# Ten tiles instead of eleven in the middle of a routed decoder block, with two half blocks side by side

## Chip, core and metric

One NeuronCore of a Trainium2 chip. The metric is the device time of one execution in microseconds; a kernel's time is the median of its runs. The engines are TensorE (PE), VectorE (DVE), ScalarE (ACT), GpSimd (POOL) and the queue engine SyncE (SP); each works through its own instructions in order, and semaphores order them among each other.

## What is computed

A post-norm decoder layer on 1024 tokens of width 256, in float32:

```python
x = layernorm(x + attention(x))            # 4 sequences of 256; one score matrix for all heads
x = layernorm(x + xattn(x, ids, ctx))      # expert by token id, 4 experts, F = 256
x = layernorm(x + ffn(x, Wr, br, Wg, Wu, Wd))
out = x

def xattn(h, ids, ctx):                    # e = min(clip(id) // 3125, 3)
    y_e = (silu(h @ ctx[e].T) * (h @ ctx[e].T)) @ ctx[e]
    return y_e for the token's e

def ffn(h):                                # top 1 of 4 experts, d_ff = 1024
    p = softmax(h @ Wr + br); e = argmax(p)
    return p[e] * ((silu(h @ Wg[e]) * (h @ Wu[e])) @ Wd[e])
```

## The kernel before

**Three stages.** *Attention* works on four sequences. *The middle* is xattn: tokens are sorted by expert into blocks of 128 rows; a scatter (`scatter1`, POOL, indirect writes to the DRAM array `x1_sorted`) puts every token into its slot, and `sorted_rows` (SP) reads tile after tile back into `rows[:, t]`. Up to eight whole blocks and the partly filled last blocks of four experts fit into T = 11 tiles of 128 rows. *The expert block* is ffn: tokens are scattered again (`scatter2`, to `x2_sorted`), now into regions by expert, and read back (`routed_row`) as T2 = 10 tiles; the tenth, `JOINT` = 9, holds two blocks of at most 64 rows side by side, each with its own expert. The weights come in four quarters of the hidden width; `items` is the list of the 40 pairs (quarter, tile), quarter by quarter.

**The middle, tile t.** `tx` transposes the rows on PE, ACT copies them (`x1copy`), `up` multiplies by the context block of the tile's expert (a register loaded by `ctx_off` from the table `off1` gives its place in `ctx_f`), ACT applies SiLU (`silu`), DVE multiplies (`hidden`), PE transposes (`th`), ACT copies, `down` multiplies back. The loop over i puts `up(i)`, `th(i - 1)` and `down(i - 2)` behind each other. DVE adds the residual and takes moments (`residual`); for the last two tiles (`ADDED_BY_PE`) PE adds the residual by an identity product and ACT evicts the sum (`evict`), whose moments DVE takes (`evicted_stats`, `evicted_moments`). The up and down products carry four extra columns with the router's logits.

**Routing, by group.** `GROUPS` cuts the eleven tiles into (0 to 2), (3, 4), (5, 6), (7, 8), (9, 10). For each group DVE forms the variance (`variances`), POOL raises it to -1/2 (`root2`), DVE makes the shifts (`shifts`), ACT normalises (`norm2`), DVE takes the largest logit and its mask (`choose`, ending in line 1292), PE counts (`rank`), DVE makes slots (`place`), and POOL writes the rows (`scatter2`). The first seven tiles (`ROUTED`) decide the first three tiles of the expert block (`EARLY` = 3): blocks already known to be full. The other tiles need all of them.

**Tables of the expert block.** On DVE: `early_table` and `early_offsets` for tiles 0 to 2; `early_chosen` and `late_tables` count blocks by size and give the rows of tiles 3 to 5 (line 1110 is the running sum, `block_table` compares and sums); `late_offsets` their weights; `last_rows` (inside the loop at i = 1) the rows of tiles 6 to 10, `joint_tables` (i = 3) the experts of the joint tile, `last_offsets` (i = 4) the weights of tiles 6 to 8. SP waits for each (`row_table`) and then issues the row transfers; the joint tile's own weights (`load_w32`) are issued between tile 7's rows and tile 8's.

**The expert block, item j.** `ftx` transposes the rows, ACT makes a high part (`fxhi`), DVE the low part (`fxlo`, line 1381); `fup` is three products per half (lines 563 to 565, high by high, high by low, low by high); ACT `fsilu` (1046), DVE `fhidden` (1453), PE `fth` (846), ACT `fhhi` (1054), DVE `fhlo` (1461), PE `fdown`. The joint tile multiplies in plain float32, each half with its expert's weights in half the array's columns (`fup_joint`, line 825; `fdown_joint`, 836). In the loop `fup(i)`, `fth(i - 1)`, `fdown(i - 2)` follow each other.

**Weights.** A quarter has four chunks, one an expert, of three pieces of 128 x 512. ACT makes the high part of a piece (`split`, line 930), POOL the low part (line 474), both placed beside the items of the quarter before:

```python
share = [0, 1, 2, 1, 2, 1, 2, 1, 2, 0]
```

is the number of pieces beside each tile. SP loads chunk n into a slot when the low parts of the chunk three before are done. A quarter's first product waits for all twelve.

**The end.** In the last quarter DVE finishes a tile (`finish`, `finish_norm`), POOL makes the root (line 478), ACT normalises (`norm_row`, 1059) and POOL writes the rows out (line 552); the root of tile t + 1 stands ahead of the write of tile t.

PE runs products without use (`idle_products`, line 571) where it waits, so that its clock does not fall.

Of the kernel before, what the change touches and what calls it, by code (L numbers as in the profile page):

```python
# [6 lines left out]
ALU = mybir.AluOpType  # L7
ACT = mybir.ActivationFunctionType
AX = mybir.AxisListType
# [12 lines left out]
E = 4  # L22
# [6 lines left out]
T = (TOKENS + E * (P - 1)) // P  # L29
# [20 lines left out]
T2 = T - 1  # L50
JOINT = T2 - 1
# [7 lines left out]
GROUPS = [(0, 3), (3, 5), (5, 7), (7, 9), (9, 11)]  # L59
# [6 lines left out]
def route_kernel(nc, aw, xT_in, x_in, ids_in, wr_in, br_in, ctx_in, ctxn_in, wffn_in, out):  # L66
# [3 lines left out]
    with ExitStack() as ctx:  # L70
# [34 lines left out]
        tile_no = sb("tile_no", [P, T])  # L105
# [4 lines left out]
        tile_no1 = sb("tile_no1", [P, T])  # L110
        ones32 = sb("ones32", [P, 3 * BLOCKS])
# [23 lines left out]
        block_wrap = sb("block_wrap", [P, T])  # L135
        joint_expert = sb("joint_expert", [P, 2], I32)
        flags = sb("flags", [P, 3, BLOCKS])
        count3 = sb("count3", [P, 3, BLOCKS])
# [3 lines left out]
        block_no = sb("block_no", [P, T])  # L142
        past = sb("past", [P, T, E - 1])
        expert = sb("expert", [P, T])
        off1 = sb("off1", [P, T], I32)
        off2 = sb("off2", [P, T], I32)
        row2 = sb("row2", [P, T], I32)
# [13 lines left out]
        has_slot = rows[:, T - 2:T, :].rearrange("p t c -> p (t c)")[:, 0:T * BLOCKS].rearrange("p (t j) -> p t j", t=T)  # L161
# [22 lines left out]
        acc = arena[:, 0:T2 * D].rearrange("p (t d) -> p t d", t=T2)  # L184
        W32 = T2 * D + T * 2 * BLOCKS
        is_slot = arena[:, T2 * D:W32].rearrange("p (t j) -> p t j", t=T)
# [16 lines left out]
        x_joint = arena[:, W32 + 2 * CHUNK:W32 + 2 * CHUNK + D]  # L203
        h_joint = arena[:, W32 + 2 * CHUNK + D:W32 + 2 * CHUNK + D + FQ]
# [24 lines left out]
        d_w32 = sem("d_w32")  # L229
# [78 lines left out]
        share = [0, 1, 2, 1, 2, 1, 2, 1, 2, 0]  # L308
        assert sum(share) == Q_PIECES and len(share) == T2

        def quarter_pieces(q, t):
            a = q * Q_PIECES + sum(share[:t])
            return range(a, a + share[t])

        CONSTS = 25

        items = [(q, t) for q in range(NQ) for t in range(T2)]
# [4 lines left out]
        def _(sp):  # L322
# [66 lines left out]
            for t in range(EARLY, LATE):  # L389
                if t not in r:  # L390
                    r[t] = first_row(t)
                routed_row(t, r[t])
# [1188 lines left out]
```

## Time and profile before

| | us |
|---|---|
| median of three runs | 188.86 (188.37 to 189.16) |
| the profiled execution | 189.77 |
| its span | 186.9 |
| PE busy / weight loads / DVE / POOL / ACT | 169.5 / 127.6 / 126.5 / 101.3 / 98.0 |

The times below are those of the span, in us from its start. The attention stage lasts to about 35 us, the middle to 66, the expert block to 178; the rest are the last writes. The page's chain of waits follows the work that ended last back from the end; the timeline shows every instruction with its start, length, engine, line, operation and, in brackets, the engine's idle time before it and what ended that. Products are pipelined, so the length of one is longer than the distance to the next.

### The profile page before, as it was taken

To read this page: it belongs to the slowest core of one execution; us is meant where nothing else is said; L and a number is where in the kernel's file an instruction comes from. 1 tells how busy PE (TensorE), PEld (TensorE's weight loads), DVE (VectorE), ACT (ScalarE), POOL (GpSimd) and SP (SyncE) were. 2 spreads that over 40 slices of the span, in tenths; PEclk is the share of its full clock that TensorE was granted. 3 is DMA by queue.
4 is the path that set the end of the run, shared out by engine and by line. 5 is a ranking of instruction groups with operands and counts; after the bars stand their busy time and mean duration, and the time that the engine had idled before them with its cause. 6 is when DMAs were issued, how large, how long until landed. Compare 5 with 4: busy or idle time off the path is not lost.

```text
span 186.9 us, 3756 instructions
## 1 busy us (share of the span) xinstructions
PE 169.5 (91%) x944; PEld 127.6 (68%) x944; DVE 126.5 (68%) x411; ACT 98.0 (52%) x252; POOL 101.3 (54%) x127
## 2 busy tenths in 40 slices
PE   7999998899989979799899999999999999999800
PEld 2678766468868736478686788857888677887500
DVE  3489776868778958868544464443699965888740
ACT  3258889345476543357553966652666422344430
POOL 8100766626636646557745097860688810266683
PEclk9999999999999999999999999999999999999975
DMA  5999998347999341236982475455670003511020
GB/s 139 366 339 414 381 381 340 114 129 216 388 321 407 124 122 34 76 91 226 328 298 96 150 315 172 168 168 172 256 249 5 0 0 106 234 55 57 22 81 12
DMA packets 14580, 35.28 MB, mean 189 GB/s; under 512 B 1886, under 2 KB 8416, under 8 KB 14434
## 3 DMA queue, kind: packets, MB, share of 16 engines
q1 hardware_dynamic: 12880, 31.84, 49.1%
q0 software_dynamic: 1392, 3.22, 4.7%
q8 instruction: 9, 0.15, 0.3%
q14 instruction: 9, 0.07, 0.1%
q10 hardware_dynamic: 290, 0.01, 0.1%
HBM read 26.57 MB, written 9.15 MB: 191 GB/s over the span
## 4 chain that ended last, share of the span: by engine, by line
PE 62%; DVE 15%; issue 6%; DMA 6%; POOL 5%; ACT 1%; SPq 1%; POOLq 1%; DVEq 0%; ACTq 0%
PE bank L563 12%; PE bank L565 12%; PE bank L564 11%; PE bank L740 6%; DMA rows<-x_sorted 4%; PE bank L846 4%; PE bank L717 4%; PE bank L825 3%; PE bank L571 3%; POOL rstd L478 2%; DVE stats L1202 2%; DVE buf L1199 2%; POOL out_tokens L552 2%; PE bank L836 2%; DMA x_sorted<-buf,slot 2%
## 5 line engine op out<-in xcount | busy, mean ns | idle before, releaser
L474 POOL TENSOR_TENSOR w_lo<-stage,w_hi 128x512 fp32r<-128x512 f32 x40 | 51.5, 1309 | 32.9 <-ACT w_hi L930 28.0
L1046 ACT ACTIVATE gate<-bank 128x256 f32<-128x256 f32 x40 | 15.4, 385 | 47.3 <-PE bank L565 39.8
L1453 DVE TENSOR_TENSOR hid<-bank,gate 128x256 f32<-128x256 f32 x40 | 17.0, 424 | 29.9 <-ACT gate L1046 29.7
L563 PE MATMUL bank<-w_hi,xr 128*128 x72 | 30.0, 416 | 1.3 <-issue 0.8
L564 PE MATMUL bank<-w_lo,xr 128*128 x72 | 28.4, 394 | 0.0
L565 PE MATMUL bank<-w_hi,xr 128*128 x72 | 28.4, 394 | 0.0
L930 ACT ACTIVATE w_hi<-stage 128x512 fp32r<-128x512 f32 x45 | 26.7, 631 | 1.7 <-DMA stage<-in_w_ffn 1.1
L478 POOL TENSOR_TENSOR rstd<-mv,mhalf 128x1 f32<-128x1 f32 x18 | 10.9, 608 | 28.2 <-DVE mv L1192 27.2
L563 PE MATMUL bank<-w_hi,hT 128*128 x72 | 23.3, 323 | 0.0
L565 PE MATMUL bank<-w_hi,hT 128*128 x72 | 20.3, 281 | 0.0
L564 PE MATMUL bank<-w_lo,hT 128*128 x72 | 20.2, 281 | 0.0
L563 PEld LDWEIGHTS bank<-w_hi,xr 128*128 128x128 f32 x72 | 13.5, 188 | 5.6 <-issue 3.8
L846 PEld LDWEIGHTS bank<-ident,hid 128*128 128x128 f32 x80 | 10.6, 140 | 9.5 <-issue 4.6
L846 PE MATMUL bank<-ident,hid 128*128 128x128 f32 x80 | 15.6, 277 | 1.2 <-issue 0.9
L518 POOL DMA_INDIRECT x_sorted<-buf,slot x11 | 11.1, 1006 | 8.5 <-DVE slot L1301 3.9
L565 PEld LDWEIGHTS bank<-w_hi,xr 128*128 128x128 f32 x72 | 13.5, 188 | 3.1
L1461 DVE TENSOR_TENSOR hT<-bank,hT 128x256 fp32r<-128x256 f32 x36 | 15.0, 416 | 0.3 <-ACT hT L1054 0.3
L564 PEld LDWEIGHTS bank<-w_lo,xr 128*128 128x128 f32 x72 | 13.6, 189 | 1.6
L571 PE MATMUL bank<-ones 128*128 128x512 bf16 x47 | 13.2, 432 | 1.1 <-POOL ones L426 1.1
L563 PEld LDWEIGHTS bank<-w_hi,hT 128*128 128x128 f32 x72 | 13.6, 189 | 0.2 <-issue 0.2
L564 PEld LDWEIGHTS bank<-w_lo,hT 128*128 128x128 f32 x72 | 13.7, 190 | 0.0
L552 POOL DMA_INDIRECT out_tokens<-buf,outidx x10 | 10.3, 1031 | 6.2 <-issue 3.8
(214 smaller groups left out, 349.7 us busy)
## 6 DMA issues: line engine op xcount, KB each, us to landing
stage<-in_w_ffn SPq DMA_DIRECT2D x15, 768.0 KB
arena<-in_w_ffn SPq DMA_DIRECT2D x8, 768.0 KB, 4.9
rows<-x_sorted SPq DMA_DIRECT2D x20, 132.0 KB, 2.7
x_sorted<-xr SPq DMA_DIRECT2D x2, 1056.0 KB, 6.8
x_sorted<-xr SPq DMA_DIRECT2D x1, 1584.0 KB
buf<-in_x_tok SPq DMA_DIRECT2D x1, 1024.0 KB, 10.5
w_hi<-in_ctx SPq DMA_DIRECT2D x1, 1024.0 KB, 11.5
w_hi<-in_ctxT SPq DMA_DIRECT2D x1, 1024.0 KB
```

What stands on the lines that cost most here:

```text
L474: g.tensor_tensor(out=lo, in0=src, in1=hi.bitcast(F32), op=ALU.subtract).then_inc(split_lo, 1)
L478: g.tensor_tensor(out=rstd[:, buf, i:i + 1], in0=mv[:, buf, i, 1:2], in1=mhalf[:, 0:1], op=ALU.pow).then_inc(rstd_ready, 1)
L552: g.indirect_dma_start(out=out, out_offset=bass.IndirectOffsetOnAxis(ap=outidx[:, t:t + 1], axis=0), in_=buf[:, t, 0:D], in_offset=None, b ...
L563: mm(dst, xhi, whi, start=start, stop=False)
L564: mm(dst, xhi, wlo, start=False, stop=False)
L565: return mm(dst, xlo, whi, start=False, stop=stop)
L571: mm(bank[2][:, :].rearrange("p (a b) -> p a b", a=4), ones[:], idle_rhs, start=True, stop=True)
L846: last = tr(fH[j % 2][:, k * P:(k + 1) * P], hid[:, (T + j) % 2, k * P:(k + 1) * P], ident[:])
L930: a(hi, src, ACT.Copy).then_inc(split_hi, 1)
L1046: a(gate[:, (T + j) % 2, :], fA[j % 2][:, 0:FQ], ACT.Silu).then_inc(silu_done, 1)
L1453: v.tensor_tensor(out=hid[:, (T + j) % 2, :], in0=fA[j % 2][:, FQ:2 * FQ], in1=gate[:, (T + j) % 2, :], op=ALU.mult).then_inc(h_done, 1)
L1461: v.tensor_tensor(out=hT[:, j % 2, 1, :], in0=fH[j % 2][:, 0:FQ], in1=hT[:, j % 2, 0, :].bitcast(F32), op=ALU.subtract).then_inc(hlo_done, 1)
```

## The change

The middle runs ten tiles too: of the last blocks, two of at most 64 rows lie side by side in tile 9, in the middle as in the expert block. `T` is 10 in both; `MOST` = 11 stays the number of blocks in the tables.

- *Start.* The tables of the middle get a fourth class (small blocks), which is some more small operations; a block in slot 11 moves half a tile back. The two operations over `has_slot`, the reduction and the offsets `off1` go to the end of the attention stage, and the wait for them (`tables`) from `ctx_router` to just before the first `tx`.
- *Middle.* For tile 9 `up`, `down` and the added residual are pairs of half products; the second context block is copied into `ctx_joint` by a DMA on SP behind `sorted_rows`, which themselves wait for `tables`. `rank(2)` goes behind `down(8)`.
- *Groups.* The last is (7, 8, 9), with 20 idle products ahead of its `rank` instead of 12; `place(1)` comes one tile earlier.
- *Tables of the expert block.* `early_offsets` comes ahead of the last group's choice; `fxlo(0)` and `fxlo(1)` stand behind `place(3)` and the counting; behind them all row tables (`late_rows`, tiles 3 to 5, then 6 to 10); at i = 1 all offsets and the joint tile's experts in one (`late_offsets`). Tile 8's rows are loaded ahead of the joint tile's weights.
- *Low parts.* `share` differs by quarter, and a quarter's first split no longer waits for the joint tile's last product.
- *Last quarter.* The joint tile is the seventh, tiles 6, 7 and 8 follow.

```diff
-T = (TOKENS + E * (P - 1)) // P
+MOST = (TOKENS + E * (P - 1)) // P
+T = MOST - 1
-GROUPS = [(0, 3), (3, 5), (5, 7), (7, 9), (9, 11)]
+GROUPS = [(0, 3), (3, 5), (5, 7), (7, 10)]
...
-        share = [0, 1, 2, 1, 2, 1, 2, 1, 2, 0]
+        share = [[0, 0, 1, 1, 2, 2, 2, 2, 2, 0], [1, 1, 2, 1, 2, 1, 2, 1, 1, 0], [1, 1, 2, 1, 2, 1, 2, 1, 1, 0]]
...
+        in_order = list(range(T))
+        last_order = in_order[:JOINT - 3] + [JOINT] + in_order[JOINT - 3:JOINT]
+        items = [(q, t) for q in range(NQ) for t in (last_order if q == NQ - 1 else in_order)]
...
             sp.wait_ge(d_scat1[1], 16 * (CHUNKS - 2 * SORTED))
+            sp.wait_ge(tables, 1)
             for t in range(EARLY, T):
                 sorted_rows(t)
+            sp.wait_ge(d_ctx, 16)
+            sp.wait_ge(router, 2)
+            joint1 = sp.value_load(off1[0:1, JOINT + 1:MOST], min_val=0, max_val=(E - 1) * DK * CW)
+            sp.dma_start(ctx_joint, ctx_f[:, bass.ds(joint1, DK * CW)]).then_inc(d_joint, 16)
...
-            r = {t: first_row(t) for t in range(EARLY, EARLY + 2)}
+            r = [first_row(t) for t in range(EARLY, LATE)]
             sp.wait_ge(d_scat2[1], 16 * (T - ROUTED))
...
-            for t in range(LATE, JOINT - 1):
+            for t in range(LATE, JOINT):
                 routed_row(t, first_row(t))
...
             load_w32(0)
-            routed_row(JOINT - 1, first_row(JOINT - 1))
...
                 for k in range(DK):
+                    if t == JOINT:
+                        for h in range(2):
+                            r = slice(h * SMALL, (h + 1) * SMALL)
+                            last = mm(pG[t % 2][r, 0:E + D], x[:, k * P + h * SMALL:k * P + (h + 1) * SMALL],
+                                      ctx_f[:, bass.ds(offs[t] + k * CW, E + D)] if h == 0 else ctx_joint[:, k * CW:k * CW + E + D],
+                                      start=k == 0, stop=k == DK - 1, tile_position=(0, h * SMALL))
...
+            pe.wait_ge(tables, 1)
+            ctx_off(0)
             tx(0)
...
+                if 2 <= i:
+                    down(i - 2)
                 if i == 10:
                     rank(2)
-                if 2 <= i:
-                    down(i - 2)
...
-            idle_products(12)
+            idle_products(20)
             rank(3)
             idle_products(6)
...
             ftx(0)
-            rank(4)
...
-                    act.wait_ge(y_done, T + (n // E - 1) * T2)
+                    act.wait_ge(y_done, T + (n // E - 1) * T - 1)
...
             inverse_sums(3)
+            step(v.tensor_tensor(out=has_slot, in0=slot_of[:].unsqueeze(1).broadcast_to([P, MOST, BLOCKS]),
+                                 in1=tile_no1[:].unsqueeze(2).broadcast_to([P, MOST, BLOCKS]), op=ALU.is_equal))
+            step(v.tensor_tensor(out=has_slot, in0=has_slot,
+                                 in1=expert_of[:].unsqueeze(1).broadcast_to([P, MOST, BLOCKS]), op=ALU.mult))
             row_moments(3, 0)
             row_moments(3, 1)
             row_norm(3, 0)
             row_norm(3, 1)
+            step(v.tensor_reduce(out=expert[:], in_=has_slot, axis=AX.X, op=ALU.add))
+            v.scalar_tensor_tensor(out=off1[:], in0=expert[:], scalar=float(DK * CW), in1=ones_f[:, 0:MOST],
+                                   op0=ALU.mult, op1=ALU.mult).then_inc(tables, 1)
...
             early_table()
+            evicted_stats(8)
+            evicted_stats(9)
+            evicted_moments(8)
+            evicted_moments(9)
             variances(3)
+            early_offsets()
             shifts(3)
             choose(3)
             place(3)
+            early_chosen()
+            late_counts()
             fxlo(0)
             fxlo(1)
-            early_chosen()
-            late_tables()
-            late_offsets()
+            late_rows(EARLY, LATE)
+            late_rows(LATE, MOST)
...
-                    joint_tables()
                     fhidden(i)
...
+                    if i == 1:
+                        late_offsets()
...
-                if i == 1:
-                    last_rows()
-                if i == EARLY + 1:
-                    last_offsets()
```

## Rows read from the trace of the kernel before

**Rows 1.** The page: granted clock of PE in 40 equal slices, in tenths.
```profile
PEclk9999999999999999999999999999999999999975
```

**Rows 2.** The chain of waits, in order of time: start, length, what.
```profile
12.05 0.54 DVE rows L1167
...
40.21 2.15 DMA rows<-x_sorted
...
48.54 0.88 PE bank L717 x4
...
50.73 0.88 PE bank L717 x4
```

**Rows 3.** Timeline, attention to middle: start, length, engine, line, operation, idle before.
```profile
32.13 0.48 DVE L1199 SCALAR_TENSOR_TENSOR buf<-bank,rinv,buf 128x256 f32<-128x256 f32 x1 [0.91 <-DVE rinv L1146]
```

**Rows 4.** Timeline, end of the middle to the last group's mask.
```profile
64.82 1.04 PE L740 MATMUL bank<-w_hi 128*128 x4
...
65.70 2.75 PE L571 MATMUL bank<-ones 128*128 128x512 bf16 x12
...
67.00 0.39 ACT L1012 ACTIVATE buf<-bank 128x260 f32<-128x260 f32 x1 [1.79 <-PE bank L740]
...
69.26 0.15 DVE L1274 SCALAR_TENSOR_TENSOR nmr<-mv,buf 128x2 f32<-128x2 f32 x1
...
70.50 0.35 DVE L1283 SCALAR_TENSOR_TENSOR choice<-buf,br_all 128x4 f32<-128x4 f32 x2
...
71.31 0.17 DVE L1292 TENSOR_TENSOR m<-at_max 128x10 bf16<-128x10 f32 x1
```

**Rows 5.** Timeline, the expert block's first tiles.
```profile
72.42 0.50 PE L563 MATMUL bank<-w_hi,xr 128*128 x1
...
73.96 0.29 DVE L1110 TENSOR_TENSOR_SCAN nth_by_size<-ones,by_size 128x64 f32<-128x64 f32 x1
...
76.14 0.42 DVE L1453 TENSOR_TENSOR hid<-bank,gate 128x256 f32<-128x256 f32 x1
...
77.85 0.48 DVE L1306 TENSOR_TENSOR arena<-nth_by_size,tile_no 128x320 f32<-128x320 f32 x1
...
79.82 0.42 DVE L1453 TENSOR_TENSOR hid<-bank,gate 128x256 f32<-128x256 f32 x1
...
82.08 0.50 PE L563 MATMUL bank<-w_hi,xr 128*128 x1 [0.17 <-DVE xr L1381]
```

**Rows 6.** Timeline, products of two half tiles: up, then down.
```profile
97.88 1.94 PE L825 MATMUL bank<-arena 128*64 128x512 f32 x8
...
176.97 1.08 PE L836 MATMUL bank<-arena 128*64 128x256 f32 x8 [0.49 <-DVE arena L1459]
```

**Rows 7.** Timeline, tiles 5 to 7 of the first quarter.
```profile
86.28 0.49 PE L563 MATMUL bank<-w_hi,xr 128*128 x1
...
88.85 0.50 PE L563 MATMUL bank<-w_hi,xr 128*128 x1
...
91.89 0.44 PE L789 MATMUL bank<-ident,rows 128*128 128x128 f32 x2 [0.44 <-DMA rows<-x_sorted]
...
92.73 0.49 PE L563 MATMUL bank<-w_hi,xr 128*128 x1 [0.41 <-issue]
```

**Rows 8.** Timeline, splits of weights and the second quarter's first product.
```profile
96.15 0.63 ACT L930 ACTIVATE w_hi<-stage 128x512 fp32r<-128x512 f32 x1 [1.08 <-DMA stage<-in_w_ffn]
...
100.80 0.50 PE L563 MATMUL bank<-w_hi,xr 128*128 x1
```

**Rows 9.** One line's instructions: POOL's low parts, duration minimum, median, maximum in ns.
```profile
L474 POOL TENSOR_TENSOR w_lo<-stage,w_hi x40: 1264/1292/1490, 43.6 to 149.0; 128x512 fp32r<-128x512 f32 x40
```

**Rows 10.** Waits of PE from 70 us: total, times, longest.
```profile
PE bank L563 <- POOL w_lo L474: 0.2, 1, 0.2
```

**Rows 11.** Timeline, the end: rows written out by POOL.
```profile
176.21 1.04 POOL L552 DMA_INDIRECT out_tokens<-buf,outidx  x1 [1.24 <-ACT buf L1059]
...
183.26 0.97 POOL L552 DMA_INDIRECT out_tokens<-buf,outidx  x1 [0.40 <-issue]
```

More of the change, by code:

```diff
@@ L305, in route_kernel, with pieces_beside @@
         Q_PIECES = E * PIECES
-        share = [0, 1, 2, 1, 2, 1, 2, 1, 2, 0]
[L309 to L317, printed above, removed]
+        share = [[0, 0, 1, 1, 2, 2, 2, 2, 2, 0], [1, 1, 2, 1, 2, 1, 2, 1, 1, 0], [1, 1, 2, 1, 2, 1, 2, 1, 1, 0]]
+        assert all(sum(n) == Q_PIECES and len(n) == T for n in share)
+        def pieces_beside(j):
+            q, n = divmod(j, T)
+            if q == NQ - 1:
+                return range(0)
+            a = (q + 1) * Q_PIECES + sum(share[q][:n])
+            return range(a, a + share[q][n])
+        CONSTS = 26
+        in_order = list(range(T))
+        last_order = in_order[:JOINT - 3] + [JOINT] + in_order[JOINT - 3:JOINT]
+        items = [(q, t) for q in range(NQ) for t in (last_order if q == NQ - 1 else in_order)]
         block = ctx.enter_context(nc.Block())
@@ L1158, in _ @@
             early_chosen()
-            step(v.tensor_tensor(out=by_expert(whole[:]), in0=per_block(pR1[:, 64:64 + E]), in1=ends[:], op=ALU.is_ge))
-            step(v.tensor_tensor(out=by_expert(flags[:, 2, :]), in0=per_block(pR1[:, 64:64 + E]), in1=begins[:],
-                                 op=ALU.is_gt))
+            counts1 = per_block(pR1[:, 64:64 + E])
+            step(v.tensor_tensor(out=by_expert(whole[:]), in0=counts1, in1=ends[:], op=ALU.is_ge))
+            step(v.tensor_tensor(out=by_expert(flags[:, 2, :]), in0=counts1, in1=begins_half[:], op=ALU.is_gt))
@@ L1171, in _ @@
-            step(v.tensor_reduce(out=expert[:], in_=has_slot, axis=AX.X, op=ALU.add))
-            v.scalar_tensor_tensor(out=off1[:], in0=expert[:], scalar=float(DK * CW), in1=ones_f[:, 0:T],
-                                   op0=ALU.mult, op1=ALU.mult).then_inc(tables, 1)
+            running(count4[:].rearrange("p s j -> p (s j)"), flags[:].rearrange("p s j -> p (s j)"))
+            step(v.tensor_tensor(out=count4[:], in0=count4[:], in1=flags[:], op=ALU.mult))
+            step(v.tensor_reduce(out=slot_of[:], in_=count4[:].rearrange("p s j -> p j s"), axis=AX.X, op=ALU.add))
@@ L1174, in _ @@
+            step(v.tensor_scalar(out=step_of[:], in0=slot_of[:], scalar1=float(MOST), scalar2=-0.5, op0=ALU.is_ge, op1=ALU.mult))
+            step(v.tensor_tensor(out=slot_of[:], in0=slot_of[:], in1=step_of[:], op=ALU.add))
             inverse_sums(0)
@@ L1486, in gates @@
+                v.tensor_tensor(out=lshift[:], in0=logit[:],
+                                in1=lmax[:].unsqueeze(2).broadcast_to([P, T, E]), op=ALU.subtract).then_inc(lshift_ready, 1)
             def gates():
                 dve.wait_ge(lexp_done, 1)
[L1488 to L1494 removed]
+                step(v.reduce_sum(lsum[:], lexp[:], AX.X))
@@ L1495, in finish @@
+                step(v.reciprocal(topw[:], lsum[:]))
+                step(v.tensor_copy(outidx[:], rows[:, :, TOK]))
+            def finish(n):
+                t = last_order[n]
+                dve.wait_ge(y_done, len(items) + n + 1)
                 r = buf[:, t, 0:D]
-                v.scalar_tensor_tensor(out=r, in0=fY[(len(items) - T2 + t) % 2][:, 0:D], scalar=topw[:, t:t + 1],
+                v.scalar_tensor_tensor(out=r, in0=fY[(len(items) - T + n) % 2][:, 0:D], scalar=topw[:, t:t + 1],
```

213 lines of the change are left out of this document (94 added, 119 removed).

## The prediction

> **What bounds the kernel now.** I read the chain of waits first, in order of time. From about 10 to 42 us it runs through VectorE (DVE), GpSimd (POOL) and two transfers, ending with the row transfer that lands at 42.36 [rows 2]; from there to 65 us it is TensorE (PE), tile after tile of the middle, 2.19 us from the up product of one tile (48.54) to that of the next (50.73) [rows 2]. From 65 to 82 us it changes hands often: this is the entry to the expert block, read from the timeline [rows 4, 5]. Behind that it is PE again, with three places where something else ends last: the row of tile 8 [rows 7], the low parts of a new quarter [rows 8 to 10], and the last ten row writes on POOL [rows 11]. PE's granted clock stays in its highest tenth until PE's work ends [rows 1], so that everything is priced at full clock. So: a tile less in the middle counts in full, a change in the entry counts by what ends last there, and FFN work on PE is the same before and after (forty items of the same products).
>
> **The change, part by part.** Times are those of the profiled execution (span 186.9, its own time 189.77 us, 0.91 above the median of the three runs, 188.86). I work out shifts and take them from the median.
>
> *Tables of the middle.* Two operations that pick experts by slot leave the start, where DVE is not yet what ends last, and go between the reciprocal of the last batch and its first residual sum. They cost 0.54 and one as long, with 0.02 to 0.03 between, 1.12 in all [rows 2]. DVE is idle for 0.91 just there, waiting for PE's product [rows 3]; the rest, 0.2, is on the path, since the last scatter and the transfer landing at 42.36 hang on these rows: **+0.2**. The reduction and the offset behind them are covered by that scatter. About four small operations that the half blocks add at the start take the place of those two: no gain, since PE's products, not DVE, set the residual sums there. PE now waits for the offsets just ahead of the first transposes and reads a register; tile 3's row, which nothing moves forward, ends last all the same: 0 to 0.3, I take 0. The copy of the second context block (SP's queue, behind the row transfers and ahead of the pads) is not shown in any row; it has six tiles of 2.19, some 13 us, until tile 9 needs it, where a row transfer takes 2.15 [rows 2]: 0.
>
> *One tile less.* **-2.2** on PE. Tile 9 becomes two halves. The rows show two half-tile products: eight records of 512 columns in 1.94 us, eight of 256 in 1.08 [rows 6]; a whole product of the middle is 0.88 in the chain [rows 2]. So up and down cost 0.2 more each, the added residual 0.1, and the changes between whole and half arrays are not shown by a row of their own: 0 to 0.3 each, four of them; I take 0.15, near the gaps at such places. Together **+1.1** (0.5 to 1.7). In the Trainium skill, the page "TensorEngine Tiling (Array Packing)", section Key Properties, says that changing the tiling mode drains TensorE, which speaks against splitting one tile of ten; it gives no duration. By it the four changes cost something, without it the sum would be 0.6 lower. The last product of the middle thus ends at 65.86 [rows 4] + 0.2 - 2.2 + 1.1 = 65.0.
>
> *The last group.* Before, ScalarE starts to evict the last tile 1.1 after the product's modelled end (65.86 to 67.00), although it is idle; I keep that lag (0 to 1.1). From that eviction to the shift of its group is 2.26 (67.00 to 69.26); before, the choice then waits for other tables till 70.50 and its mask starts at 71.31 [rows 4]. Now two groups are one: shift 0.15, the three scores and the scan as before (0.81 from 70.50 to 71.31) and 0.17 for a third score. Eviction at 66.1, mask at 66.1 + 2.26 + 0.15 + 0.98 = 69.5 instead of 71.3. Twenty idle products in place of twelve (12 take 2.75, so 0.23 each [rows 4]) end at 65.0 + 4.6 = 69.6: no cost, but no room either.
>
> *Entry to the expert block.* Tile 0's low part now stands behind the placing and counting of the last group; before it stood ahead of them. From the mask to the scan that ends the counting took 71.31 to 74.25 [rows 5], of which two low parts, 0.84, stood between; so tile 0's low part starts 2.1 behind the mask, lasts 0.42, and the first expert product starts at 72.1 instead of 72.42 [rows 5]: **-0.3**. Tile 0's row comes no earlier: it hangs on the seventh scatter, whose tile has not moved. All row tables now come before the first hidden product: that of three tiles some 1.4, that of five 1.95 (77.85 until the hidden product at 79.82 could start [rows 5]). Behind the second low part (72.6) they end near 75.7; the first hidden product, at 76.14 before, gains 0.4. What it frees lies behind it: five tiles' tables no longer stand between the hidden product of tile 0 and that of tile 2, which was held to 79.82. Now the order is hidden 0 (76.1 end), low part of tile 2 (76.5), product (some 1.5), SiLU (0.4), hidden 2 at 78.4; the offset tables (0.8) fit in that time. **Hidden 2 and with it the fourth product (82.08) come 1.4 earlier**, to 80.7 (bounds 0.8 to 2.2). This is the sum of all the parts so far, not one to be added to them.
>
> *Tile 8's row.* Before, its transfer stood behind the loads of the joint weights. PE waits 0.44 for it and 0.41 for its low part, and the iteration takes 3.88 (88.85 to 92.73) where the one before takes 2.57 (86.28 to 88.85) [rows 7]: **-1.3**. Now it is issued directly behind tile 7's, ahead of those loads. Next late there is nothing until the second quarter.
>
> *Low parts placed anew.* The first quarter now begins its splits at tile 2 and has two per tile from tile 4. POOL takes 1.29 apiece [rows 9], 2.58 in an iteration of 2.57: a backlog, once there, stays. The first of the pairs is split some 3.8 behind the fourth product, at 84.5; ten pieces end at 84.5 + 0.6 + 12.9 = 98.0. The second quarter's first product, 100.80 before [rows 8], would come at 100.80 - 1.4 - 1.3 = 98.1. It just fits, so the whole -2.7 stands, and more would be stopped here. In the later quarters a piece leaves tile 8 for tile 0, which takes away PE's one wait on POOL there: **-0.2** [rows 10]. The last group's removed wait on PE at tile 6 cost nothing.
>
> *The last quarter.* The joint tile goes from tenth to seventh. Its half products, longer by 0.5 up and 0.3 down, now stand ahead of the last three tiles, and DVE finishes tile 7 ahead of the last low part. The end is POOL: from the sixth write (176.21) to the last (183.26) a power and a write alternate without a break [rows 11]. The sixth write waits for a normalisation on ScalarE that stands behind the SiLU of the last up product; with the joint tile's down product moved ahead of that product it comes 0.3 later: **+0.3** (-0.6, if the shorter last product counts, to +0.6). The joint weights of the last quarter are wanted three items earlier, still some four iterations behind their release; each us that they came later than that would count.
>
> Sum: -1.4 - 1.3 - 0.2 + 0.3 = **-2.6**: span 184.3, the profiled time 187.2, median 186.3.
>
> **The rivals.** *More comes through:* the lag of 1.1 is gone and switching costs nothing: -2.6 - 1.1 + 0.1 = -3.6, 185.3. For it: the lag belongs to one product. Against it: the low parts leave no room, they would have to come earlier as well.
>
> *The entry takes the gain back:* tile 0 now hangs on the last group's mask. Every us that the mask is later than 69.5 is a us for the first product. If it starts at 71.3 as before, -2.6 + 1.8 = -0.8: 188.1, no change. For it: scores, mask, rank and place are a chain over four engines, POOL's power behind two scatters. Against it: a whole group's round trip is gone.
>
> *Slower: the late chunk of weights.* The fourth chunk of the second quarter is loaded only when the low parts of the first are done, now two tiles later. Already before, ScalarE waits 1.08 for it, to 96.15 [rows 8]. Behind its landing L come a split (0.63) and three low parts (3.9), so the second quarter starts no earlier than L + 4.5. I expect it at 91 to 93, for the load is issued at about 86.4 and the joint weights have gone ahead by then. At L = 96.2 the whole gain is gone; behind 97.1 the kernel is over 0.5% slower; L = 98 gives 102.5, 1.8 later than before: 190.7.
>
> *The clock:* what stands still in the entry is PE. Rows 1 show no fall of the granted clock at any of the waits above, 1.1 and shorter. At 1.2 instead of 2.4 GHz one slice of 4.7 us would cost 2.3: 188.6. The Trainium skill's page "TensorE: Matmul & The Clock Gate", section Why this matters for your kernels, warns that idle gaps between bursts bring the throttle back; by it a longer wait for the mask would cost this too.
>
> **How the numbers follow.** Forecast 0.54, more 0.19, gain taken back at the entry 0.16, late chunk 0.06, clock 0.03, anything else 0.02. 0.5% of 188.86 is 0.94, about what a measurement of this kernel can tell from no change. Forecast and more are faster, and half of the entry's case: 0.81; the other half, the clock and part of the rest: 0.13 the same; 0.06 slower. The forecast's own range is 185.3 to 187.4 (bounds above); with the other cases 184.8 to 188.2.
>
> **What would show it.** Up products of ten tiles; tile 9's pair of half products at about 1.1 us; mask of the last group near 69.5 and only one behind the middle; first expert product near 72, fourth near 80.7; no wait for tile 8's row; second quarter from 98; last write 2.5 earlier. The forecast is wrong if the first expert product starts after 73, if POOL's low parts hold the second quarter, or if the last write comes less than 1 us earlier.

## The result, and the profile after

| | kernel before | changed kernel |
|---|---|---|
| median of the runs | 188.62 us (4 runs, 186.95 to 189.16) | 185.94 us (4 runs, 185.64 to 186.4) |
| span of the profiled execution | 186.9 | 183.9 |
| last write starts | 183.26 | 180.35 |

The ratio is 0.9871, interval 0.9825 to 0.9917: 2.7 us faster, where 2.6 was forecast. Several of the steps that make it up came out otherwise than predicted, and their errors nearly cancel: that the sum is so near is luck. Of the twelve runs of the kernel before that stand beside a0, e7 and e11 three were slow, and the figures given here are of the fast ones.

The page shows PE's granted clock, in the same 40 slices as [rows 1] and with the same digits:

```profile
PEclk9999999999999999999999999999999999999975
```

**End of the middle and entry.** The timeline, as [rows 4] and [rows 5] of before (start, length, engine, line, operation, idle time before it):

```profile
62.47 0.38 PE L762 MATMUL bank<-w_hi 128*64 x1
...
62.47 0.38 PE L762 MATMUL bank<-arena,w_hi 128*64 128x260 f32 x1
...
63.45 4.49 PE L577 MATMUL bank<-ones 128*128 128x512 bf16 x20
...
64.31 0.39 ACT L1038 ACTIVATE buf<-bank 128x260 f32<-128x260 f32 x1 [1.91 <-PE bank L762]
...
64.64 0.97 POOL L527 DMA_INDIRECT x_sorted<-buf,slot  x1 [0.30 <-issue]
...
67.70 0.17 DVE L1320 TENSOR_TENSOR m<-at_max 128x15 bf16<-128x15 f32 x1
...
69.44 0.94 PE L818 MATMUL bank<-ident,rows 128*128 128x128 f32 x4
...
71.04 0.49 PE L569 MATMUL bank<-w_hi,xr 128*128 x1
...
73.92 0.17 DVE L1345 SCALAR_TENSOR_TENSOR row<-block_no,ones_f 128x5 int32<-128x5 f32 x1
74.00 0.42 DVE L1465 TENSOR_TENSOR hid<-bank,gate 128x256 f32<-128x256 f32 x1
...
77.45 0.42 DVE L1465 TENSOR_TENSOR hid<-bank,gate 128x256 f32<-128x256 f32 x1 [1.46 <-ACT gate L1072]
...
79.72 0.49 PE L569 MATMUL bank<-w_hi,xr 128*128 x1 [0.17 <-DVE xr L1398]
```

The two half products of a pair start at the same moment. The middle ends at 63.5 (forecast 65.0), the mask is at 67.7 (69.5), the first expert product at 71.04 (72.1), the fourth at 79.72 (80.7). Hidden product 0 (74.00) is DVE's next instruction behind the last five tiles' row table (73.92). These times are those of one execution; in the others with the same code up to there the middle ends at 63.4 to 64.4 and the first product starts at 71.1 to 72.0.

**Start of the second quarter.** The chain of waits, which in the kernel before holds PE alone at this place, goes over ScalarE and DVE in the changed kernel (start, length, what):

```profile
98.70 0.22 PE bank L875 x2
...
99.83 0.55 issue
100.38 0.70 ACT L1112
101.09 0.59 issue
101.79 0.14 issue
101.93 1.28 ACT L1072
103.23 0.39 ACT gate L1072
103.64 0.44 DVE hid L1465
104.12 0.44 PE bank L875 x2
```

The wait for tile 8's row, as in [rows 7], is gone, and so is the wait on POOL, as [rows 10]; PE's waits from 70 us are now (what, total, times, longest):

```profile
PE bank L569 <- DVE hT L1473: 0.7, 1, 0.7
PE bank L569 <- issue: 0.6, 2, 0.4
PE bank L875 <- DVE hid L1465: 0.5, 2, 0.3
PE bank L569 <- DVE xr L1398: 0.2, 1, 0.2
```

**The lead, stage by stage.** DVE's hidden products (forty, one for each item of the FFN) have a row each in the timeline of every kernel. The table gives by how many us a kernel's hidden product of that number starts ahead of the kernel before's (84.18 for number 3, 94.83 for 7, 102.92 for 10, 106.33 for 11, 127.70 for 20, 152.72 for 30, 164.81 for 35), and in the last column the last write. Items 0 to 9 are the first quarter. The names are those of the experiments below.

| kernel | 3 | 6 | 7 | 10 | 11 | 19 | 20 | 29 | 30 | 35 | last write |
|---|---|---|---|---|---|---|---|---|---|---|---|
| changed | 2.35 | 2.42 | 3.76 | 3.76 | 2.69 | 2.67 | 2.99 | 2.99 | 3.49 | 3.52 | 2.91 |
| a0, changed again | 1.48 | 1.58 | 2.91 | 2.91 | 1.84 | 1.85 | 2.18 | 2.19 | 2.69 | 2.72 | 2.11 |
| e1 | 1.30 | 1.34 | 2.67 | 2.67 | 2.67 | 2.66 | 2.67 | 2.67 | 3.16 | 3.20 | 2.57 |
| e2 | 2.51 | 2.54 | 3.87 | 3.87 | 3.34 | 3.34 | 3.66 | 3.76 | 4.26 | 4.29 | 3.67 |
| e3 | 1.91 | 1.97 | 3.30 | 3.31 | 2.23 | 2.26 | 2.59 | 2.71 | 3.21 | 3.24 | 3.23 |
| e4 | 2.18 | 2.27 | 3.60 | 3.59 | 2.52 | 2.53 | 2.86 | 2.96 | 3.46 | 3.49 | 2.86 |
| b1 | 0.25 | 0.26 | 1.56 | 1.55 | 1.56 | 1.55 | 1.55 | 1.54 | 1.55 | 1.55 | 1.54 |
| e5 | 1.64 | 1.75 | 3.08 | 3.10 | 2.02 | 2.03 | 2.36 | 2.37 | 2.87 | 2.90 | 2.29 |
| e6 | 1.85 | 1.90 | 3.23 | 3.23 | 2.16 | 2.16 | 2.49 | 2.59 | 3.09 | 3.12 | 2.51 |
| e9 | 1.80 | 1.89 | 3.22 | 3.22 | 3.22 | 3.20 | 3.53 | 3.53 | 4.03 | 4.06 | 4.05 |
| e7 | 2.47 | 2.54 | 3.87 | 3.87 | 2.81 | 2.85 | 3.18 | 3.29 | 3.80 | 3.82 | 3.21 |
| e11 | 3.35 | 3.40 | 4.73 | 4.73 | 4.74 | 4.71 | 5.04 | 5.05 | 5.55 | 5.58 | 5.58 |

The two readings of one kernel (changed and a0) say how far a difference can be trusted. Reading along the first row: 2.35 by the fourth product; 1.34 more between items 6 and 7; 1.07 lost between items 10 and 11; 0.32 and 0.50 won at the starts of the third and last quarter; 0.61 lost at the end (3.52 to 2.91).

### The profile page after: what moved, and what is told of

It is laid out like the page before. It is cut to its first block, busy times and chain, and to the rows that moved or that the text cites. A ratio compares the mean times of both kernels' runs of the same rounds, so it can differ in the third digit from the quotient of the medians.

```text
span 183.9 us, 3733 instructions
## 1 busy us (share of the span) xinstructions
PE 169.9 (92%) x948; PEld 125.3 (68%) x948; DVE 123.3 (67%) x398; ACT 96.2 (52%) x247; POOL 99.5 (54%) x126
## 3 DMA queue, kind: packets, MB, share of 16 engines
q0 software_dynamic: 1344, 3.22, 4.8%
## 4 chain that ended last, share of the span: by engine, by line
PE 69%; DVE 9%; issue 7%; POOL 6%; ACT 4%; DMA 3%; POOLq 1%; DVEq 0%; ACTq 0%
PE bank L569 13%; PE bank L570 12%; PE bank L571 12%; PE bank L875 5%; PE bank L854 4%; PE bank L767 3%; PE bank L730 3%; PE bank L577 3%; PE bank L583 2%; PE bank L640 2%; POOL out_tokens L558 2%; POOL rstd L487 2%; PE bank L865 2%; POOL x_sorted L527 2%; DMA x_sorted<-buf,slot 2%
## 5 line engine op out<-in xcount | busy, mean ns | idle before, releaser
L577 PE MATMUL bank<-ones 128*128 128x512 bf16 x55 | 15.0, 425 | 1.1 <-POOL ones L434 1.1
L527 POOL DMA_INDIRECT x_sorted<-buf,slot x10 | 10.1, 1006 | 9.2 <-DVE slot L1329 6.5
L1080 ACT ACTIVATE hT<-bank 128x256 fp32r<-128x256 f32 x36 | 13.7, 380 | 0.6 <-PE bank L875 0.6
```

Source lines behind the costliest of these rows:

```text
L577: mm(bank[2][:, :].rearrange("p (a b) -> p a b", a=4), ones[:], idle_rhs, start=True, stop=True)
```

## The experiments

Theory: the lead is made at the entry and by tile 8's row, as forecast; 1.07 is given back because a split now stands beside tile 0 of the second quarter, on ScalarE's queue ahead of the exponential of the gates and its two table loads. Chief rival there: the loads alone, against something that has not moved.

**e1: no low part beside tile 0 of the second quarter.**

```
-share = [..., [1, 1, 2, 1, 2, 1, 2, 1, 1, 0], ...]     (second list)
+share = [..., [0, 1, 2, 1, 2, 1, 2, 1, 2, 0], ...]
```

> The changed kernel, with the low parts beside the second quarter (for the third) placed as in the kernel before: none beside tile 0, two beside tile 8. In the changed kernel ScalarE has at the start of the second quarter a wait for tile 8's product (0.44) and a split (0.63) ahead of the exponential and its two table loads (1.28 each); its eleventh SiLU starts 103.23, TensorE's transposes of it 104.12, and the lead over the kernel before falls from 3.74 at the second quarter's first product (97.06 against 100.80) to 2.67 at its joint product (119.84 against 122.51). Theory, the split on top of the loads: without it the loads start at about 99.3, the SiLU at 102.2, the lead stays about 3.6 at the joint product; about 0.2 goes again where the third quarter's first product waits for the last low part; 185.94 - 0.8 = about 185.1. Rival, the table loads alone: they are the same before and after, so they took nothing then that they would not take now; with the kernel 3.7 earlier something else that has not moved (the logits, the joint tile) ends last there, the lead is 2.7 again at the joint product, 186.0 or, with the wait at the third quarter, 186.2.

Measured: 185.75 us, ratio 0.9843 (0.9794 to 0.9891). The loss between items 10 and 11 is 0.00; in the seven kernels of the table that have the split there, ahead of the exponential (changed, a0, e3 to e7), it is 1.06 to 1.08, at leads from 2.91 to 3.87. So the rival falls: a limit that had not moved would have taken more from a larger lead, and e9 and e11, without the split there, keep leads of 3.22 and 4.73 whole. ScalarE's timeline, changed kernel first, then e1:

```profile
98.74 0.38 ACT L1072 ACTIVATE gate<-bank 128x256 f32<-128x256 f32 x1 [1.89 <-PE bank L571]
99.02 0.27 ACT L1078 ACTIVATE arena<-bank 128x128 f32<-128x128 f32 x1
99.73 0.63 ACT L956 ACTIVATE w_hi<-stage 128x512 fp32r<-128x512 f32 x1 [0.44 <-PE bank L571]
100.38 1.28 ACT L1112 ACT_TABLE_LOAD   x1
101.68 0.24 ACT L1112 ACTIVATE lexp<-lshift 128x40 f32<-128x40 f32 x1
101.93 1.28 ACT L1072 ACT_TABLE_LOAD   x1
103.23 0.39 ACT L1072 ACTIVATE gate<-bank 128x256 f32<-128x256 f32 x1
```

```profile
99.83 0.38 ACT L1072 ACTIVATE gate<-bank 128x256 f32<-128x256 f32 x1 [1.90 <-PE bank L571]
100.11 0.27 ACT L1078 ACTIVATE arena<-bank 128x128 f32<-128x128 f32 x1
100.40 1.28 ACT L1112 ACT_TABLE_LOAD   x1
101.69 0.24 ACT L1112 ACTIVATE lexp<-lshift 128x40 f32<-128x40 f32 x1
101.95 1.28 ACT L1072 ACT_TABLE_LOAD   x1
103.24 0.38 ACT L1072 ACTIVATE gate<-bank 128x256 f32<-128x256 f32 x1
```

From one SiLU to the next 4.49 against 3.41: the wait of 0.44 and the split of 0.63. The 0.32 at the third quarter's start is gone too, as expected: with two pieces beside tile 8 again the third quarter's first product starts no sooner than the last low part lets it (this ends 122.79, the product starts 122.93). The time itself settles nothing: 185.75 lies nearer to the changed kernel's 185.94 than to the forecast 185.1, and the intervals of the two ratios overlap. The profiled execution entered the expert block 1.05 later than the changed kernel's; a0 shows that one kernel's executions differ there by as much as 0.87.

**e2: the exponential ahead of that split** (code shortened).

```
+if i == T: wait lshift_ready; lexp = Exp(lshift)
 for k in pieces_beside(i): split(k)
-if i == T: wait lshift_ready; lexp = Exp(lshift)
```

> The changed kernel with one thing turned round: the exponential of the gates stands ahead of the split beside tile 0 of the second quarter, not behind it. Theory, the split and its wait on top of the table loads: the wait of 0.44 goes, the split of 0.63 still stands ahead of the SiLU; the exponential's load starts at 99.3, the split at 100.8, the SiLU of item 11 at 102.75 in place of 103.23: 0.45 of the 1.07 come back, lead at the second quarter's joint product 3.1, about 185.5. Rival, the table loads alone: no change, lead 2.7, 185.9. Rival, the wait for the product alone is the cause: nearly all comes back, lead 3.6, 185.0.

Measured: 185.01 us, ratio 0.9842 (0.9802 to 0.9883). Loss 0.53 in place of 1.07: half, so that both the wait and the split count, as by the theory, and neither rival holds.

**e3: the joint tile tenth again in the last quarter.** `last_order = in_order`.

> The changed kernel with the joint tile tenth again in the last quarter, the rest unchanged. The prediction's step says that moving it to seventh costs 0.3, the traces say about 0.5 (lead 3.39 at the last quarter's first product, 147.17 against 150.56, and 2.91 at the last write, 180.35 against 183.26). By these the last write comes 0.3 to 0.5 earlier, 185.5 to 185.6. Rival: the lead shrank for another reason (writes on GpSimd end last, at their own pace of some 1.8 each), so that the order of the tiles does nothing: 185.9. Rival: the move is a gain that something else hides, as the joint tile's low part and down product are shorter at the end the other way: with the joint tile last it is slower by up to 0.5, 186.4.

Measured: 185.59 us, ratio 0.9855 (0.9815 to 0.9895). From item 35 to the last write the lead goes 3.24, 3.23: nothing is lost, where the move loses 0.61. Both rivals fall. The writes of the changed kernel, as [rows 11], then those of e3:

```profile
173.25 1.04 POOL L558 DMA_INDIRECT out_tokens<-buf,outidx  x1 [1.19 <-ACT buf L1086]
...
180.35 0.97 POOL L558 DMA_INDIRECT out_tokens<-buf,outidx  x1 [0.40 <-issue]
```

```profile
172.98 1.04 POOL L558 DMA_INDIRECT out_tokens<-buf,outidx  x1 [1.25 <-ACT buf L1086]
...
180.03 0.97 POOL L558 DMA_INDIRECT out_tokens<-buf,outidx  x1 [0.40 <-issue]
```

Against [rows 11] the sixth write leads by 2.96 and 3.23, the last by 2.91 and 3.23: what is lost is lost ahead of the sixth write. Most of it stands between hidden products 38 and 39, ahead of the last up product, where the joint tile's down product now is: 2.83, where two whole tiles in a row take 2.33.

**e4: tile 8's row behind the joint weights again.** Its `routed_row` is moved back behind `load_w32(0)`.

> The changed kernel with tile 8's row again behind the joint weights' loads, as in the kernel before. The prediction's step: TensorE waits for that row and its low part, and the iteration of tile 8 takes 3.9 in place of 2.57: the second quarter's first product 1.3 later, at 98.4, and 187.2. The traces of before and after agree (lead 2.36 at the fourth product, 3.74 at the second quarter's first). Rival: the row's place costs less because the joint weights' loads are now issued 2 us or more earlier against the fourth product: 0.5 or less, 186.4. Rival: the stall behind, at the second quarter's start, is set by something that does not move (the exponential's input), and takes it up: 186.0.

Measured: 185.91 us, ratio 0.988 (0.9838 to 0.9922). Items 6 to 7 win 1.33 as ever: the prediction's step does not hold for the changed kernel. The first rival of the expectation does, with nothing lost where it allowed up to 0.5. SyncE's queue (start, length, line), before and then e4:

```profile
84.64 0.85 SPq L402 DMA_DIRECT2D arena<-in_w_ffn  x2
86.25 0.33 SPq L379 DMA_DIRECT2D rows<-x_sorted  x1
```

```profile
80.25 0.85 SPq L411 DMA_DIRECT2D arena<-in_w_ffn  x2
81.86 1.20 SPq L390 DMA_DIRECT2D rows<-x_sorted  x1
```

**b1: the kernel before with that row alone moved ahead of the joint weights.**

> The kernel before with one part of the change alone: tile 8's row is moved ahead of the joint weights' loads, nothing else. With the row behind these loads again (the experiment before) the changed kernel lost nothing, so the row's place can't be what brings its 1.3 between the hidden products of tiles 6 and 7. Theory, the tables: in the changed kernel the joint weights are asked for 81.14 and not 84.64, as the last rows' tables now stand ahead of the first hidden product, and either way is enough for the row; the last chunk of the second quarter's weights comes earlier for the same reason. In the kernel before, the chunk stays late (ScalarE waits 1.08 for it, to 96.15, and GpSimd's last low part ends 100.66, 0.14 ahead of the quarter's first product): here hidden products 7 to 9 come 1.3 earlier, and that of the second quarter's first tile only 0.1 to 0.4: 188.3 at the kernel before's 188.6, no change that can be measured. Rival, the prediction's step: row alone is worth 1.3 to the end, and the low parts follow it: 187.3. Rival, the row waits for its scatter or transfer engines, not behind the loads: hidden product 7 unmoved, 188.6.

Measured: 186.79 us, ratio 0.9913 (0.9881 to 0.9946). Items 6 to 7 win 1.30, and all of it reaches the last write. So here the step holds, and it was my second theory that fell: the chunk of weights does not hold the quarter. ScalarE waits 0.32 for it, to 93.83, where before it waited 1.08, to 96.15 [rows 8]:

```profile
93.83 0.63 ACT L929 ACTIVATE w_hi<-stage 128x512 fp32r<-128x512 f32 x1 [0.32 <-DMA stage<-in_w_ffn]
```

Together with e4: the row's new place is enough for the 1.3 in the kernel before, and something else in the changed kernel is enough without it; they do not add. That this other thing is the earlier tables is read from SyncE's queue (joint weights asked for at 81.14 in the changed kernel, 84.64 before); no run moves the tables alone.

**e5: the first quarter's low parts placed as before.** `share[0] = [0, 1, 2, 1, 2, 1, 2, 1, 2, 0]`.

> The changed kernel with the first quarter's low parts placed as in the kernel before (one beside tile 1, two beside tile 2, ... two beside tile 8). The prediction's step: the late placing costs nothing and just fits, 0.2 ahead of need; so the old placing gives the same, 185.9, leads at hidden products 2, 6 and 10 unchanged against those of the changed kernel's executions (within its own row of first product 71.04 to hidden product 2 at 77.45: 6.41). Theory 2: a split beside tiles 1 and 2 stands on ScalarE ahead of the copies and the SiLU of the entry, and holds it: from the first product to hidden product 3 0.3 to 0.9 longer than 10.79 (71.04 to 81.83), 186.4. Theory 3: early low parts bring the low parts' end forward by a micro-second or two, which is worth nothing, since they end 0.15 ahead of need as it is.

Measured: 186.18 us, ratio 0.9873 (0.9837 to 0.991). From the first product (71.70) to hidden product 3 (82.54) 10.84, against 10.79; items 6 to 10 as in the changed kernel. The late placing is worth nothing and costs nothing that can be seen: theory 2 of the expectation, a split that holds up the entry, falls.

**e6: the last five tiles' row tables behind the first hidden product** (code shortened).

```
 late_rows(EARLY, LATE)
-late_rows(LATE, MOST)
 ...
-if i == 1: late_offsets()
+if i == 1: late_rows(LATE, MOST)
 fhidden(i)
+if i == 1: late_offsets()
```

> The changed kernel with the row tables of the last five tiles no longer ahead of the first hidden product on VectorE but behind it and behind the low part of tile 2, and the offset tables behind the second hidden product. In the changed kernel the first gate is there at 73.11 and the hidden product starts 74.00, when these tables are done. Theory, the tables hold it: hidden product 0 starts 2.1 behind the first product (2.96 in the changed kernel), hidden product 2 5.5 behind it (6.41), the fourth product 0.8 earlier, and this comes through: 185.1. The joint weights are asked for some 1.5 later for it, still ahead of the kernel before's 84.64; tile 8's row and the last chunk just bear that. Rival: the gain at hidden product 0 is gone at hidden product 3, since the rows of tiles 3 and 4 or the offsets end last there: 185.9. Rival: the last chunk of the second quarter, which is loaded behind the joint weights, comes later by 1.5 and holds the low parts and the second quarter's first product: 185.9 to 186.9.

Measured: 185.0 us, ratio 0.9815 (0.9775 to 0.9854). Behind the first product (71.89) hidden product 0 starts 2.11, number 2 5.55, as by the theory, but number 3 10.44 (10.79): of 0.86 only 0.35 is left. The nine executions with the tables placed as in the changed kernel (changed, a0, e1 to e5, e7, e9) have 2.75 to 3.12, 6.18 to 6.57 and 10.56 to 11.07 here, so that the gains at numbers 0 and 2 are clear and the 0.35 is hardly more than the spread. The first rival holds in part, by another way: it is the offsets, not because they come late themselves but because they now stand on DVE ahead of the low part that tile 0's down product needs; e11 puts them behind it (start, length, engine, line, idle time before it).

```profile
77.67 0.38 PE L569 MATMUL bank<-w_hi,hT 128*128 x1 [0.48 <-DVE hT L1472]
```

**e9: e1 and e3 together,** with the piece beside tile 5, not 8: `[0, 1, 2, 1, 2, 2, 2, 1, 1, 0]`.

> The changed kernel with two parts undone at once: in the second quarter no low part beside tile 0 (its piece stands beside tile 5, where the first of these experiments had it beside tile 8), and the joint tile tenth again in the last quarter. By the traces of the two experiments that did one each: no loss at the second quarter's start (1.07 in four executions that had the split, 0.00 in the one that had not), the 0.32 at the third quarter's start stays won as one piece stands beside tile 8, and no loss at the end (0.61 with the joint tile seventh, 0.00 with it tenth): 185.9 - 1.07 - 0.6 = 184.2. Rival: the parts overlap, as the end is set by writes at GpSimd's own pace: 184.8. Rival: both are within what one execution differs from the next: 185.5 to 185.9.

Measured: 184.6 us, ratio 0.9782 (0.9748 to 0.9816). 0.00 lost at items 10 to 11, 0.33 won at the third quarter's start, 0.01 lost at the end. The median is 1.3 under the changed kernel's, and by the ratios, each taken against the kernel before run beside it (0.9782 and 0.9871), 1.7; the losses of 1.07 and 0.61 make 1.7. The rivals are out by the stages; by the time, the intervals of the two ratios do not overlap.

**a0: the changed kernel once more.**

> The changed kernel itself, unaltered, once more: how far two executions of it differ, stage by stage. Theory, the differences between executions arise ahead of the fourth product and stay: hidden product 0 somewhere between 73.9 and 74.9 as in the six experiments that share the stretch up to there, the loss at the second quarter's start 1.07, the gains at the third and last quarter's starts 0.32 and 0.50 and the loss at the end 0.61, each within 0.1; 185.9 with a spread of 0.5. Rival: the stages themselves vary by some tenths, and the leads read from one execution of each kernel hold no better than that.

Measured: 185.94 us, ratio 0.9878 (0.9826 to 0.993). Every stage behind the fourth product is the same within 0.03; the lead at the fourth product is 0.87 smaller. The rival falls for everything behind the fourth product; ahead of it executions do differ.

**e7: the tenth tile of the middle whole.** `t == JOINT` is made false in the up and down products, and the wait for the second block goes; the second half's own expert is left out, as its rows are multiplied with the first half's.

> The changed kernel with the tenth tile of the middle taken whole (one block's weights for all 128 rows, so that the second half's experts are left out): no half products, no changes between whole and half arrays. The prediction's step prices the halves at 1.1 (0.5 to 1.7): from tile 8's up product to the end of the last product 7.93 in the changed kernel (55.58 to 63.51) would be 6.8. Theory, the two halves of a pair run at the same time (in the changed kernel both records of a pair start at the same moment and last 0.38) and a change costs about 0.1: 7.6 to 7.8. What follows, by either: the entry hangs on tile 0's row, 4.8 behind the seventh scatter, which is no earlier, so the first expert product comes no earlier against that scatter and the time is 185.9; rival for that, it hangs on the mask of the last group: 185.6 by the theory, 184.8 by the prediction's step.

Measured: 185.66 us, ratio 0.9872 (0.9813 to 0.9932). From tile 8's up product (55.78) to the end of the last product (63.42) 7.64, against 7.93 (7.82 to 8.16, mean 7.93, in the ten executions with halves): the halves cost 0.29 in all (0.2 to 0.5). The first product starts 6.49 behind the seventh scatter (64.60), 6.40 in the changed kernel: an earlier end of the middle does not bring it forward.

**e11: e9 with the tables placed as in e6, the offsets further back,** behind `fhlo(0)`.

> The experiment that undid two parts (no low part beside tile 0 of the second quarter; joint tile tenth in the last quarter) with the tables placed otherwise in addition: the last five tiles' row tables behind the first hidden product and the low part of tile 2, the offset tables behind the low part of the first hidden product's transpose (in the experiment on these tables alone they stood ahead of it, and TensorE waited 0.48 there, so that of 0.9 won at hidden product 2 only 0.4 was left at hidden product 3). Theory: hidden product 0 at 2.1, hidden product 2 at 5.5, hidden product 3 at 9.9 behind the first product (2.96, 6.41, 10.79 in the changed kernel), and 0.9 comes through: 184.6 - 0.9 = 183.7. Rival: the rows of tiles 3 and 4, or the offsets, end last at the fourth product: 0.4 comes through, 184.2. Rival: the low parts of the first quarter, which ended 0.15 ahead of need, or the last chunk of weights, which is asked for a little later, take it back at the second quarter's first product: 184.6.

Measured: 183.87 us, ratio 0.9788 (0.973 to 0.9846); the runs beside it gave 188.1 for the kernel before and 185.94 for the changed one. Behind the first product (70.77) hidden products 0, 2 and 3 start 2.10, 5.56 and 10.06 (forecast 2.1, 5.5, 9.9): 0.73 is left against the changed kernel's 10.79, half a micro-second against the nearest of the nine executions, and nothing takes it back later. What still waits in PE from 66 us:

```profile
PE bank L865 <- DVE arena L1470: 0.5, 1, 0.5
PE bank L569 <- DVE xr L1398: 0.3, 1, 0.3
PE bank L818 <- DMA rows<-x_sorted: 0.2, 1, 0.2
```

It has the lowest median of all, 2.1 under the changed kernel run beside it. Whether it is under e9 as a whole was not measured side by side, and by the ratios to the kernel before it is not (0.9788 against e9's 0.9782).

The chain of waits of this execution also shows what the entry hangs on: the seventh scatter's data (64.25), tile 0's row, its transposes:

```profile
64.25 2.45 DMA x_sorted<-buf,slot
66.87 2.16 DMA rows<-x_sorted
...
69.17 0.83 PE bank L818 x4
```

## Why the prediction was right or wrong

**Half products (1.1 in the sum): wrong, 0.29.** The pair's two products were counted as if one followed the other, and four changes at 0.15, a figure that no row of before shows, were put on top. The rows showed otherwise: eight records of 512 columns in 1.94 [rows 6] can be read as four pairs, 0.485 a step, and a whole step of 260 columns is 0.22, which makes 0.43 for 512. In the Trainium skill, the page "TensorEngine Tiling (Array Packing)", section Key Properties, has beside the rule on draining that was cited a second one, that different tiles work in parallel; the trace agrees with the second (both records at 62.47) and leaves less than 0.3 for four drains and everything else.

**The lag of 1.1 at the eviction: not a constant.** From the product's end (63.51) to the eviction (64.31) it is 0.8 in the changed kernel, 0.7 in a0, 0.0 in e7. The mask came at 67.7, not 69.5: 1.5 of that is the earlier end of the middle, of which the step above explains 0.8 and the rest is no more than executions differ, and 0.3 is the shorter lag.

**Entry (1.4, bounds 0.8 to 2.2): inside the bounds, 1.8, but with the wrong wait ahead of the first product.** In seven executions whose code is the same up to there (changed, a0, e1 to e4, e9) the lead at item 3 is 1.30 to 2.51, mean 1.93; the two executions with the code of before differ by 0.25, mean 0.12: a gain of 1.8. Counted from the seventh scatter, which takes most of the spread away, it has two parts. The first product comes 0.8 sooner (6.40 to 6.56 behind the scatter in the seven, 7.23 and 7.24 with the code of before), where 0.3 was forecast. From there to item 3 it is 1.0 (10.56 to 11.07 against 11.76 and 11.80), where 1.1 was: here the mechanism was right.

The forecast let the first product hang on the last group's mask. The mask came 1.8 earlier than forecast, which left tile 0's row to end last, 4.80 behind the seventh scatter (64.64 to 69.44; it is 4.80 to 4.96 in the seven). In the kernel before, the first transposes came 5.59 behind it, and their weight load waited for the first tiles' offsets on DVE, which the change puts ahead of the last group's choice; the forecast has no term for that move. Before, then changed:

```profile
70.42 0.16 DVE L1328 SCALAR_TENSOR_TENSOR off<-expert,ones_f 128x3 int32<-128x3 f32 x1
70.64 0.29 PEld L789 LDWEIGHTS bank<-ident,rows 128*128 128x128 f32 x2 [0.19 <-DVE off L1328]
```

```profile
65.96 0.16 DVE L1356 SCALAR_TENSOR_TENSOR off<-expert,ones_f 128x3 int32<-128x3 f32 x1
```

This is read from the traces; no run moves the offsets alone. Behind the first product the forecast did see that the row tables of five tiles would stand ahead of hidden product 0 (it has them end near 75.7; 72.6 + 1.4 + 1.95 is 75.95, by which the gain would have been 1.2). What it did not ask is whether they could stand behind it: that is worth 0.8 at number 0, 0.7 of it through (e6, e11).

**Tables at the start (+0.2): 0.24** where they stand: from the reciprocal to the residual sum of [rows 3] it is 1.31 (30.97 to 32.28, with no idle time before the sum) against 1.07 (31.06 to 32.13). What of it reaches the middle is less than two executions differ.

**Tile 8's row (1.3): size right, cause double.** The row's place is enough in the kernel before (b1), and not needed in the changed one (e4), where the earlier tables, as far as SyncE's queue shows, do it.

**Low parts (just fit; late chunk a rival): right.** They end 96.91, the second quarter's first product starts 97.06, 3.74 earlier than [rows 8]. The rival with the late chunk did not come: in the changed kernel ScalarE waits for no chunk there, and in b1 for 0.32 in place of 1.08. That the low parts were placed anew made no difference (e5).

**The second quarter's start (not in the sum): 1.07 lost.** The prediction followed the piece that goes from tile 8 to tile 0 on POOL, where it takes a wait away, and not on ScalarE, where its split and the split's wait stand ahead of two table loads of 1.28. It costed a moved step on one queue out of two. In the Trainium skill, the page "ScalarE: Activation LUTs", section What ACT_TABLE_LOAD costs, gives 1283 ns for a load and 1380 for a drain, 2.66 us for each change of table. The trace agrees on the load and shows no drain: from the first load to the SiLU are 2.85 (100.38 to 103.23), two loads and the exponential of 0.24, which leave 0.05.

**Later quarters (0.2): 0.82.** The start of the third quarter wins 0.32, of the last 0.50; [rows 10] list 0.2 for one wait. e1 undoes the first of them. No run changes the third list of `share` alone, so that the 0.50 has the same cause is not shown.

**The end (+0.3, bounds -0.6 to +0.6): 0.61,** at its bound; the place is right (the joint tile's down product ahead of the last up product and so ahead of the sixth write), and e3 takes it back whole.

Sum by these: -1.8 - 1.33 + 1.07 - 0.82 + 0.61 = -2.3, with -2.7 and -2.2 between the medians of the two comparisons. The forecast of -2.6 came out near by luck: 0.4 too little at the entry and 0.6 too little at the quarters stood against 1.4 of losses not seen or under-sized. The clock as a rival did not come: PE's granted clock stays in its highest tenth until the last two slices, as before.

## What to carry to other kernels

Cost a step that is moved on every queue that issues a part of it: here the low part was followed on POOL, and its split on ScalarE, in front of a pair of table loads, cost three times what the move won there (1.07 against 0.32). Before adding a gain for a transfer moved forward, ask whether another part of the change makes its predecessor earlier too; two cures for one wait do not add. And compare kernels by the change of their lead from stage to stage: behind the fourth product it repeats within 0.1, where the leads themselves differ by 0.9 between executions of one kernel.

## What the runs showed of the hardware

- Two half-tile products of a pair run at the same time (both records 62.47, 0.38), and changing between whole and half arrays four times, with all else that the halves need, cost 0.29 (0.2 to 0.5 by execution).
- A change of the activation table and back cost its two loads, 1.28 each, and 0.05 more (changed kernel, 100.38 to 103.23, the exponential of 0.24 between them).
- Two executions of one kernel differ by 0.9 ahead of the fourth product (first product 71.04 and 71.98) and by no more than 0.03 from stage to stage behind it (changed and a0).
